# Second attention's step loop walked two steps at a time

**Profile.** How to read it: one execution, slowest core, us unless ns; L and a number is a source line. 1 busy time by engine, 2 the same in 40 slices (tenths; PEclk the granted TensorE clock), 3 DMA queues, 4 the chain that set the end, 5 groups by cost and what they waited for, 6 DMA issues and landing times. The chain is left out here.

```text
span 2942.5 us, 78518 instructions
## 1 busy us (share of the span) xinstructions
PE 2514.6 (85%) x30119; PEld 1676.2 (57%) x30119; DVE 2250.4 (76%) x4695; ACT 2026.3 (69%) x2825; POOL 1587.2 (54%) x984
## 2 busy tenths in 40 slices
PE   6982499999999999999999999848852999999465
PEld 4651377777777777777777777638730233333265
DVE  4764599999899998999999999666664887875365
ACT  3552598989898989889888989517731466667221
POOL 3550577777777777777777777337721000110064
PEclk9995699999999999999999999859975799999688
DMA  5994634223423343334333431121144332220313
GB/s 190 309 292 115 126 82 94 69 72 80 94 69 73 80 95 73 72 76 93 77 72 79 87 79 37 46 61 51 52 127 105 62 63 60 56 53 13 94 41 90
DMA packets 268963, 261.97 MB, mean 89 GB/s; under 512 B 73657, under 2 KB 246297, under 8 KB 268569
## 3 DMA queue, kind: packets, MB, share of 16 engines
q1 hardware_dynamic: 256368, 229.66, 32.1%
q0 software_dynamic: 7168, 14.69, 1.7%
q10 hardware_dynamic: 5056, 12.61, 1.3%
HBM read 184.96 MB, written 71.33 MB: 87 GB/s over the span
## 5 line engine op out<-in xcount | busy, mean ns | idle before, releaser
L1106 POOL TENSOR_TENSOR attention_prob<-attention_prob,attention_side 128x1024 f32<-128x1024 f32 x512 | 1119.4, 2187 | 366.9 <-ACT attention_prob L1199 366.7
L1237 DVE CUSTOM_DVE_ANT_0 attention_prob<-attention_s_ps,attention_away 128x1602 f32<-128x1602 f32 x512 | 934.5, 1825 | 123.0 <-PE attention_s_ps L1149 111.2
L1199 ACT ACTIVATE attention_prob<-attention_prob,attention_lowest 128x1602 f32<-128x1602 f32 x512 | 836.9, 1635 | 140.4 <-DVE attention_lowest L1237 135.1
L1159 PE MATMUL attention_t_ps<-ident,attention_prob 128*128 128x128 f32 (+1 forms) x6656 | 867.7, 278 | 6.9 <-POOL attention_prob L1106 6.9
L1159 PEld LDWEIGHTS attention_t_ps<-ident,attention_prob 128*128 128x128 f32 (+1 forms) x6656 | 716.3, 141 | 204.7 <-issue 183.7
L1210 ACT COPY attention_turned_sb<-attention_t_ps 128x512 f32<-128x512 f32 x1024 | 543.7, 582 | 54.5 <-PE attention_t_ps L1159 41.7
L1252 DVE TENSOR_TENSOR attention_turned_sb<-attention_t_ps,attention_side_t 128x512 f32<-128x512 f32 (+1 forms) x640 | 438.6, 685 | 58.3 <-PE attention_t_ps L1159 58.2
L1173 PE MATMUL attention_o_ps<-attention_turned_sb,attention_values 128*8 128x128 f32 x13312 | 459.5, 273 | 0.0
L1173 PEld LDWEIGHTS attention_o_ps<-attention_turned_sb,attention_values 128*8 128x8 f32 x13312 | 311.6, 89 | 77.1 <-ACT attention_turned_sb L1210 36.9
L801 ACT ACTIVATE attention1late_prob<-attention1late_b_ps 128x1024 f32<-128x1024 f32 (+1 forms) x256 | 262.0, 1024 | 124.2 <-PE attention1late_b_ps L741 119.0
L838 DVE CUSTOM_DVE_ANT_0 attention1late_waste<-attention1late_a_ps,attention1late_away 128x449 bf16<-128x449 f32 x512 | 296.8, 624 | 55.8 <-PE attention1late_a_ps L710 51.8
(11 more groups left out here) (238 smaller groups left out, 2619.5 us busy)
## 6 DMA issues: line engine op xcount, KB each, us to landing
attention_mask<-in_mask SPq DMA_DIRECT2D x32, 800.5 KB, 6.1
k_stack<-context_part SPq DMA_DIRECT2D x48, 400.2 KB, 6.2
attention_side<-in_side SPq DMA_DIRECT2D x32, 512.0 KB, 4.1
v_rows<-context_v_stage SPq DMA_DIRECT2D x16, 832.0 KB, 5.6
attention_values<-v_rows SPq DMA_DIRECT2D x64, 208.0 KB, 3.4
attention_queries<-q_stack SPq DMA_DIRECT2D x64, 192.0 KB, 4.6
context_ctx_t<-in_ctx_t ACTq DMA_DIRECT2D x14, 800.5 KB, 7.6
attention_keys<-k_stack SPq DMA_DIRECT2D x64, 150.2 KB
```

What stands on the lines that cost most here:

```text
L1106: nc.gpsimd.tensor_tensor(prob[:, n % NSLOT, 0:GT * P], prob[:, n % NSLOT, 0:GT * P], side[:, qt], ALU.mult).then_inc(weighted, 1)
L1159: last = nc.tensor.transpose(t_ps[0:m, bank, j * P:(j + 1) * P], prob[:, (step * HG + j) % NSLOT, kt * P:kt * P + m], ident[:])
L1199: nc.scalar.activation(prob[:, n % NSLOT], prob[:, n % NSLOT], ACT.Exp, bias=lowest[:, u:u + 1], scale=-1.0, accum_out=total[:, u:u + 1]). ...
L1237: nc.vector.tensor_tensor_reduce(prob[:, n % NSLOT].rearrange("p (a k) -> p a k", a=2), s_ps[:, :, 0:HALF], away[:, qt].rearrange("p (a k) ...
```

**Timings so far.**

| what | value |
|---|---|
| time, median of 3 | 2947.7 us (2943.97 to 2947.89) |
| the profiled execution: time, span | 2944.42 us, 2942.5 us |
| whole span, busy: PE, DVE, ACT, POOL | 2514.6, 2250.4, 2026.3, 1587.2 us |
| 2304 to 2725 us (the steps): length | 421.00 us |
| PE, PEld, DVE, ACT busy there | 411.44, 139.61, 314.19, 287.59 us |
| granted TensorE clock there, share of full | 0.99 |
| exponential of a step (L801, ACT) x256 | 1024 ns mean, 124.2 us idle before it |

**Reference program.**

```python
def _L1_xattn_ref(q, k, v, mask, wq, bq, wk, bk, wv, bv, wo, bo):
    ...
    scores = jnp.einsum('bhqd,bhkd->bhqk', query, key_h) * scale
    scores = jnp.where(mask == 0, jnp.float32(-1000000000.0), scores)
    attn = jax.nn.softmax(scores, axis=-1)
    x = jnp.einsum('bhqk,bhkd->bhqd', attn, value)
    x = x.transpose(0, 2, 1, 3).reshape(q.shape[0], -1, H * DK)
    return x @ wo.T + bo
```

**Patch.**

`walk` takes steps t0 and t0 + 1 together. On TensorE the score function is cut in two, `score` (four score matmuls) and `mask_out` (four mask products). A pair has four units, the scores of both steps, the mask products of both, the value products of both (each two steps behind, as before), then turns, rows and projections of both. ScalarE and VectorE follow the same walk. Buffers (SLOTS, PRING, `b_ps`) and AHEAD stay as they are.

```diff
-    def walk(unit=None, turn_low=None, score=None, value=None, turn=None, rows=None, project=None):
+    def walk(unit=None, turn_low=None, score=None, mask_out=None, value=None, turn=None, rows=None, project=None):
...
-        for t in range(TSTEPS + LAG + 4):
-            a_unit(2 * t + AHEAD)
-            a_unit(2 * t + AHEAD + 1)
-            if t < TSTEPS and score:
-                score(t)
-            at = t - LAG
-            if 0 <= at < TSTEPS and value:
-                value(at)
-            at -= 1
-            if at >= 0 and at % KT == KT - 1 and at < TSTEPS and turn:
-                turn(at // KT)
-            at -= 1
-            if at >= 0 and at % SB == SB - 1 and at < TSTEPS and rows:
-                rows(at // SB)
-            at -= 1
-            if at >= 0 and at % SB == SB - 1 and at < TSTEPS and project:
-                project(at // SB)
+        for t0 in range(0, TSTEPS + LAG + 4, 2):
+            pair = (t0, t0 + 1)
+            for n in range(2 * t0 + AHEAD, 2 * t0 + AHEAD + 4):
+                a_unit(n)
+            for t in pair:
+                if t < TSTEPS and score:
+                    score(t)
+            for t in pair:
+                if t < TSTEPS and mask_out:
+                    mask_out(t)
+            for t in pair:
+                if 0 <= t - LAG < TSTEPS and value:
+                    value(t - LAG)
+            for t in pair:
+                at = t - LAG - 1
+                if at >= 0 and at % KT == KT - 1 and at < TSTEPS and turn:
+                    turn(at // KT)
+                at -= 1
+                if at >= 0 and at % SB == SB - 1 and at < TSTEPS and rows:
+                    rows(at // SB)
+                at -= 1
+                if at >= 0 and at % SB == SB - 1 and at < TSTEPS and project:
+                    project(at // SB)
...
                                 nc.tensor.matmul(b_ps[:, t % 2, par, k, :], keys[rows, r, g, k, kt * P:(kt + 1) * P],
                                                  queries[rows, r, g, k, :], start=(k == 0), stop=False)
+
+                    def mask_out(t):
+                        kt = t % KT
                         if t == 0:
                             pe.wait_ge(away_t_made, 2)
                         for par in range(2):
...
-                    walk(unit, turn_low, score, value, turn, rows, project)
+                    walk(unit, turn_low, score, mask_out, value, turn, rows, project)
...
-                    walk(None, turn_low, score, value, None, rows, None)
+                    walk(None, turn_low, None, score, value, None, rows, None)
...
-                    walk(unit, None, None, None, turn, None, project)
+                    walk(unit, None, None, None, None, turn, None, project)
```

**Outcome.** Change in run time: +4.2%.

The changed kernel took 3069.5 us (median of 4, 3059.43 to 3073.29) against 2946.68 us before: ratio 1.0415, 95% interval 1.040 to 1.043. That is 123 us more. The forecast was 3020 us with a range to 3045 us: slower, as forecast, but by 123 us instead of 73 us, outside the range.

A forecast was written before the change was run, and what follows sets the result against it. The prediction took TensorE to bound the kernel where the change acts. It summed 2947.7 + 78 (bursts) + 4 (last pairs) - 10 (waits around turns) to about 3020 us, range 2985 to 3045.

The forecast's parts named there:

- TensorE bounds the stage, nothing may pass in its order, and the fourth unit waits for VectorE's release of the first: On TensorE, three PSUM slots make a pair's fourth unit start 1.20 us after the first, adding 1.00 us per pair.
- The pair saves about 0.33 us by fewer changes from one kind of matmul to the next: On TensorE, a pair has three fewer changes of kind, each seeming to cost 0.1 to 0.13 us.
- 0.67 was forecast: Net loss in us per pair carrying a burst: 1.00 added less 0.33 saved; over 117 pairs, 78 us.
- Waits around the turns vanish inside the new wait, 5 to 20 us less: In TensorE's order, some waits around the turns may vanish inside the fourth unit's wait; entered as 10 us less.
- The last pairs, without units, lose 4 us: In the last 11 pairs, two exponentials of 1.02 us in a row hold the next pair's second score, perhaps 4 us more.
- The gaps are short, so the clock stays: TensorE's granted clock was expected to stay at 2.4 GHz because the gaps are short; no time was added for it.

**Why the prediction was right in direction and too small.**

The forecast was 3020 us with a range of 2985 to 3045; the kernel took 3069.5 us. The main cause of the 123 us is the burst of four units (first-pass matmuls) of a pair of steps on a ring of three PSUM slots. With only that undone (two units ahead of the scores, two ahead of the value products, everything else paired) the kernel took 2948.55 us, the time of before. With only that done (four units together ahead of every even step, otherwise the old order) it took 3075.33 us. Two things follow from the burst: its own wait, which the prediction had, and a lower TensorE clock, which it had not expected.

Point by point:

- **TensorE bounds the stage, nothing may pass in its order, and the fourth unit waits for VectorE's release of the first.** Right. The trace shows 0.65 us idle in front of the fourth unit, and 1.20 us from first to fourth, the predicted figure.
- **The pair saves about 0.33 us by fewer changes from one kind of matmul to the next.** Right. Mask products saved 0.13 us per pair (0.55 us against twice 0.34), value products 0.11 (0.99 against twice 0.55), and scores 0.11 if the fourth unit is given its 0.20 of the 0.73 us that it and they take (against twice 0.32). The pair as a whole came out at 3.47 us against 2.81, 0.66 us more where 0.67 was forecast. The Trainium skill says on its page "TensorEngine Tiling (Array Packing)", section Key Properties, that changing the tiling mode drains TensorE. The trace agrees: scores, mask products and value products have tiles of different shapes (51x128, 64x64, 128x9), and each of them got about 0.1 us cheaper where it was followed by its own kind instead of another.
- **Waits around the turns vanish inside the new wait, 5 to 20 us less.** Wrong in sign. At full clock a batch took 32.28 us against 26.48: 5.80 more, of which eight pairs at 0.66 make 5.28. The other 0.5 us per batch, 8 us in all, go with the batch's end, where the transpose of the rows now directly follows the turn that it needs, and waits 0.56 us: with transpose and projection moved elsewhere in the pairs, a batch at full clock took 30.9 us.
- **The last pairs, without units, lose 4 us.** Too much. The plain ones lost what was forecast (2.77 us against twice 1.21), but most of those with a turn gained (2.77 against 1.83 and 1.21). Summed, the eleven took 31.7 us against 31.4, and the last batch 20.1 against 19.9.
- **The gaps are short, so the clock stays.** This is the step that failed. In the stage the granted clock was 0.90 of full speed against 0.99. It dropped to half, 1.2 GHz, 21 times, five times for about 10 us and otherwise for about 3.4; in one such stretch sixteen value products took 1.90 us instead of 1.05. Twelve of the falls came at or just behind a batch's end, nine in its middle. Thirteen batches of the trace together are 37.7 us above 32.28 us each, the fifteenth has some 3.6 us and the first 1.5. No single wait was long (1.0 us at most, for a unit of a burst); ahead of one fall at a batch's end three stood in one pair (0.56, 0.17 and 0.31 us). With the transpose and the projection moved in between mask and value products, bursts kept, the granted clock was 0.97 and the time 3016.06 us, 53 us less than the changed kernel; about 18 of these are saved waits, the rest clock. So here the order of the work decided whether the clock stayed; which waits set off a fall is not shown, as the falls in the middle of the batches went too, where the waits were nearly the same. On the page "TensorE: Matmul & The Clock Gate" of the Trainium skill, section "What's actually happening", the reduced clock is the default and activity lifts it. The trace agrees: the clock fell after stretches in which TensorE idled for part of the time, and it rose at 2395 us after TensorE had been busy for all of 3.5 us at 1.2 GHz; but 4.6 us of unbroken work from 2384.9 us on had not lifted it.

The sum: about 83 us of order at full clock, waits less savings (thirteen batches 74.6 together, the first 4.9, the last two 3.8), and 43 us of clock make the 126 us by which the steps grew from their first mask products to those of the last pair (542.35 us against 416.19). The forecast had put the clock at nothing and the turns at 10 us less instead of 8 more. Why the clock fell in most batches and not in others with the same order (three of thirteen kept it) is not settled. That pairing gains nothing even when the burst is undone was shown: without it the second step's scores wait 0.26 us for the second exponential in a row, and a plain pair takes 3.00 us.

**What to carry to other kernels.**

When steps are grouped to save changes of kind on an engine, count every ring that the grouped work goes through: a group larger than its ring needs a release from within itself, once per group, and if that release is slower than the group is issued, as here by 0.65 us, the bounding engine waits. Keep producer and consumer apart when whole stages of a loop are lined up (here turn and transpose, exponential and next scores). And where an engine was gapless, price a new wait at both levels of its clock: here a third of the loss was the clock.

**What was not expected of the hardware.**

TensorE's granted clock fell from 2.4 to 1.2 GHz after nothing but short waits (TensorE busy 0.73 and 0.56 us of the two microseconds ahead of one fall), and it came back about 10 us later. With a batch's transpose and projection moved apart from its turn, and the bursts kept, it mostly stayed at full speed (1.00 in a batch with TensorE busy 26.15 of 31.10 us). The bursts by themselves are not harmless: put into the old step-by-step order they brought seven falls, two of them of about 17 us. And the same two waits, 0.64 and 0.27 us, were followed by a fall at 2401.9 us in the changed kernel and by none at the same place of the other order.
